# A decoder layer with a mixture of experts: the shared expert in groups of four blocks, the routing weights in two parts, the first mixer head in another order, x laid out by position

## The edit

- The shared expert goes by four groups of four blocks. For each group its 352 hidden columns are cut in three pieces (128, 128, 96), which makes twelve units. A unit's up matmuls have the weights stationary and 512 columns of x (four blocks) moving, so the hidden values come out already turned; they are split into three bf16 parts, and the matmuls down take bf16 weights, nine for each block of 256 columns, with two blocks' results in one bank of PSUM. ScalarE (ACT) and VectorE (DVE) do three operations of 512 columns each for a unit. The first unit's up matmuls stand in the mixer's last steps.
- The routing weights of the first twelve blocks are made earlier: the exponential by ACT, then a sum and one power by POOL. Those of the last four blocks stay on POOL, with two powers instead of three.
- The ranks use a sum over the one-hot rows of each earlier set (`hsum`) instead of a matmul for each row.
- x is transposed by the host to position, block, feature, and read so; two later loads of ACT's queue wait for a later piece of x.
- The first mixer head's two products are made one block earlier on POOL, its second convolution stands ahead of the last transpose of x1, and one copy stands ahead of the last block's normalised output.

```diff
+BG = 4
+SU = len(SP_) * B // BG
+SLOTS_H = 5
...
-        xp = [sb(f"xp{k}", [P, 3 * C, S], BF16) for k in range(RING)]
+        xq0 = sb("xq0", [P, RING, 3 * C, S], BF16)
+        xp = [xq0[:, k, :, :] for k in range(RING)]
+        XQ = RING * 3 * C * S // 2
+        xq = [xq0[:, :, :, :], roomy[:, E * 2 * D - 2 * D - XQ:E * 2 * D - 2 * D].bitcast(BF16).rearrange(
+            "p (o k s) -> p o k s", o=RING, k=3 * C)]
...
-        sw2s = sb("sw2s", [P, 3, D])
+        sw2s = sb("sw2s", [P, 3, D], BF16)
...
+        p_pair = [(p_kv, p_qs[:, 0, :]), (p_y[:, :], p_x2[:, :])]
+        p_mult = [p_t[:, :, :].rearrange("p g s -> p (g s)"), p_kv]
+        p_left = [p_8, p_qs[:, 0, :]]
...
+        p_z = [p_o[:, :], p_s]
...
-                sp.dma_start(xall[:, q * 4:q * 4 + 4, :], x_v[:, q * 4:q * 4 + 4, :]).then_inc(xall_in[q], 16)
+                sp.dma_start(xall[:, q * 4:q * 4 + 4, :], x[:, q * 4:q * 4 + 4, :]).then_inc(xall_in[q], 16)
...
-            def load_parts(b, k):
+            def load_parts(b):
+                g = b // BG
                 sp.wait_ge(parts_ready, b + 1)
-                if not (known(b) and b < RING):
-                    sp.wait_ge(sa_done, b - RING + 1)
-                sp.dma_start_transpose(xp[k][:, :, :], parts[:, one(b), 0:PARTS].rearrange("p o d -> p (o d)")
-                                       ).then_inc(xp_in[k], 16)
+                if g >= 2:
+                    sp.wait_ge(sa_done, 3 * (g - 1))
+                sp.dma_start_transpose(xq[g % 2][:, b % BG, :, :], parts[:, one(b), 0:PARTS].rearrange("p o d -> p (o d)")
+                                       ).then_inc(shp_in[g % 2], 16)
...
+                if h >= HEADS - BG - 1 and h < HEADS - 1:
+                    load_parts(h - (HEADS - BG - 1))
             for h in range(HEADS):
                 second(h, h % 2)
             load_x1(HEADS - 1, 1)
-            for b in range(RING):
-                load_parts(b, b)
             sp.wait_ge(prod_done, 2 * HEADS)
-            for b in range(RING, B):
-                load_parts(b, b % RING)
-                if b - RING < W2_PARTS:
-                    r = slice((b - RING) * E // W2_PARTS, (b - RING + 1) * E // W2_PARTS)
-                    sp.dma_start(w2s[:, r, :, :], w2[:, r, :, :]).then_inc(w2_in, 16)
+            for b in range(BG, 2 * BG):
+                load_parts(b)
+            for k in range(W2_PARTS):
+                r = slice(k * E // W2_PARTS, (k + 1) * E // W2_PARTS)
+                sp.dma_start(w2s[:, r, :, :], w2[:, r, :, :]).then_inc(w2_in, 16)
+            for b in range(2 * BG, B):
+                load_parts(b)
...
-                    sp.wait_ge(sa_done, B - RING + t + 1)
+                    sp.wait_ge(sa_done, SU - 3)
...
             convolve(0, 0, 0)
+            turn_x1(B - 2, 0)
             pe.wait_ge(shifted_ready, B)
             pe.wait_ge(p_ready, B)
             pe.wait_ge(res_ready, B)
+            convolve(0, 1, 0)
             turn_x1(B - 1, 1)
-            convolve(0, 1, 0)
...
-            def shared_up(b, j, part=None):
-                if part != 1:
-                    pe.wait_ge(xp_in[j], 16 + 16 * (b // RING) if known(b) else (b - j) * 4 + 16)
-                steps_up = [(q, c, k) for q in range(3) for c in range(C) for k in range(2)]
-                for q, c, k in steps_up if part is None else steps_up[part * 6:part * 6 + 6]:
-                    last = pe.matmul((p_a, p_b)[k], xp[j][:, q * C + c, :], sw13s[:, c, k * SI:(k + 1) * SI],
-                                     start=(q == 0 and c == 0), stop=(q == 2 and c == C - 1))
-                if part != 0:
+            def shared_up(u, lo=0, hi=12):
+
+                g, k = u // 3, u % 3
+                first, n = SP_[k]
+                if lo == 0:
+                    pe.wait_ge(shp_in[g % 2], 16 * BG * (g // 2 + 1))
+                    if u == 0:
+                        pe.wait_ge(prod_done, 2 * HEADS)
+                    elif u == 1:
+                        pe.wait_ge(logit_ready, HEADS)
+                        pe.wait_ge(x2T_ready, HEADS)
+                    else:
+                        pe.wait_ge(sh_ready, u - 1)
+                steps_up = [(q, c, m) for q in range(3) for c in range(C) for m in range(2)]
+                for q, c, m in steps_up[lo:hi]:
+                    last = pe.matmul(p_pair[u % 2][m][0:n, :], sw13s[:, c, m * SI + first:m * SI + first + n],
+                                     xq[g % 2][:, :, q * C + c, :], start=(q == 0 and c == 0), stop=(q == 2 and c == C - 1))
+                if hi == 12:
                     last.then_inc(sa_done, 1)
...
-                pe.wait_ge(hot_ready, g + 1)
+                if hi < HEADS:
+                    pe.wait_ge(hot_ready, g + 1)
+                else:
+                    pe.wait_ge(hot_in, g + 1)
                 if g == 0:
                     pe.wait_ge(prod_done, 2 * HEADS - 1)
-                    pe.matmul(p_rank[:, 0:1, :], cstb[:, B_STRI:B_STRI + P], hot[:, 0:1, :], start=True, stop=True)
-                for n in range(lo * TOP, min(hi * TOP, NB - 1)):
-                    pe.matmul(p_rank[:, n + 1:NB, :], cstb[:, B_ONES:B_ONES + P],
-                              hot[:, n:n + 1, :].to_broadcast([P, NB - 1 - n, E]), start=(n == 0), stop=False)
-                lo = max(lo * TOP, 1)
-                return pe.matmul(p_rank[:, lo:hi * TOP, :], cstb[:, B_STRI:B_STRI + P], hot[:, lo:hi * TOP, :],
-                                 start=False, stop=(hi == HEADS))
-
-            def count_of(lo, hi):
-
-                if lo == 0:
+                last = pe.matmul(p_rank[:, lo * TOP:hi * TOP, :], cstb[:, B_STRI:B_STRI + P], hot[:, lo * TOP:hi * TOP, :],
+                                 start=(g == 0), stop=False)
+                if hi < HEADS:
+                    pe.matmul(p_rank[:, hi * TOP:NB, :], cstb[:, B_ONES:B_ONES + P],
+                              hsum[:, g:g + 1, :].to_broadcast([P, NB - hi * TOP, E]), start=False, stop=False)
+                for n in range(lo * TOP, hi * TOP - 1):
+                    last = pe.matmul(p_rank[:, n + 1:hi * TOP, :], cstb[:, B_ONES:B_ONES + P],
+                                     hot[:, n:n + 1, :].to_broadcast([P, hi * TOP - 1 - n, E]),
+                                     start=False, stop=(n == NB - 2))
+                return last
+
+            def count_of(g):
+
+                if g == 0:
                     pe.wait_ge(parts_ready, TAIL)
-                for n in range(lo * TOP, hi * TOP):
-                    last = pe.matmul(p_count, cstb[:, B_ONES:B_ONES + P], hot[:, n, :], start=(n == 0), stop=(n == NB - 1))
+                if g < len(HOT_SETS) - 1:
+                    return pe.matmul(p_count, cstb[:, B_ONES:B_ONES + P], hsum[:, g, :], start=(g == 0), stop=False)
+                for n in range(HOT_SETS[g][0] * TOP, NB):
+                    last = pe.matmul(p_count, cstb[:, B_ONES:B_ONES + P], hot[:, n, :], start=False, stop=(n == NB - 1))
                 return last
...
             score(HEADS - 5, 1)
-            rank_of(0)
+            pe.wait_ge(ffn_in, 16 * 2)
+            shared_up(0, 0, 1)
             turn_back(HEADS - 1, 1)
             turn_x2(HEADS - 3, 1)
             score(HEADS - 4, 0)
-            pe.wait_ge(ffn_in, 16 * 2)
-            shared_up(0, 0, 0)
-            rank_of(1)
+            rank_of(0)
+            shared_up(0, 1, 2)
             turn_x2(HEADS - 2, 0)
             score(HEADS - 3, 1)
-            shared_up(0, 0, 1)
+            rank_of(1)
+            shared_up(0, 2, 5)
+            turn_x2(HEADS - 1, 1)
+            score(HEADS - 2, 0)
             rank_of(2)
-            score(HEADS - 2, 0)
-            count_of(0, HOT_SETS[2][1])
-            turn_x2(HEADS - 1, 1)
+            for g in range(3):
+                count_of(g)
             score(HEADS - 1, 1)
+            shared_up(0, 5, 8)
             rank_of(3)
-            count_of(*HOT_SETS[3])
+            count_of(3)
+            shared_up(0, 8, 10)
             rank_of(4)
-            count_of(*HOT_SETS[4]).then_inc(rank_done, 1)
...
+            count_of(4).then_inc(rank_done, 1)
+            shared_up(0, 10, 12)
+
+            def shared_down(g):
+                last_g = g == B // BG - 1
+
+                def block(i, ks):
+                    for k in ks:
+                        lo, n = SP_[k]
+                        u = 3 * g + k
+                        pe.wait_ge(sparts_ready, u + 1 if u < SU - 1 else SU + i // 2)
+                        for q in range(3):
+                            last = pe.matmul(p_z[i // 2][:, i % 2 * D:(i % 2 + 1) * D],
+                                             shp[u % SLOTS_H][0:n, q, i * S:(i + 1) * S], sw2s[0:n, k, :],
+                                             start=(k == 0 and q == 0), stop=(k == 2 and q == 2))
+                    return last
+                if g >= 1:
+                    pe.wait_ge(z0_ready, 2 * g - 1)
+                if not last_g:
+                    block(0, range(3))
```

(217 more changed lines are left out.)

59 lines of the change are left out of this document (16 added, 43 removed).

## What the kernel has to compute

```python
x = _layernorm(x + attn(x, ...))                      # 16 heads, keys and values masked by importance
x = _layernorm(x + xattn(ctx, ctx, x, ssm_kernel, D, 8))  # kv = k_i * v_j; convolved along l; times q; summed over i
x = _layernorm(x + ffn(x, gate_w, w1, w2, w3, sw1, sw2, sw3))

def _mlp(x, w1, w2, w3):
    a = x @ w1.T                                      # shared expert: 352 hidden columns, routed: 176
    b = x @ w3.T
    return (silu(a) * b) @ w2.T

scores = sigmoid(xf @ gate_w.T)                       # ffn, on 2048 tokens and 16 experts
topv, topi = top_k(scores, 2)
topv = topv / topv.sum(-1)                            # the routing weights
y = _mlp(xf, sw1, sw2, sw3) + sum_e _mlp(xf, w1[e], w2[e], w3[e]) * dw[:, e]
```

## The kernel as it stood

| | |
|---|---|
| time, median of three runs | 404.97 us (404.41 to 408.01) |
| profiled execution: its own time, and its span | 406.98 us, 405.1 us |
| 0 to 12 us: DMA share, rate | 0.73, 244 GB/s |
| 12 to 23 us: DMA share, rate | 0.97, 319 GB/s |
| 104 to 122 us (attention to mixer): PE busy, granted clock | 11.76 of 18 us, 0.81 |
| 204 to 214 us (end of the mixer): PE busy, granted clock | 9.54 of 10 us, 1.00 |
| 214 to 222 us (ranks and places): PE busy, granted clock | 6.91 of 8 us, 0.57 |
| 222 to 270 us (scatter, shared expert): PE busy, granted clock | 48.0 of 48 us, 1.00 |
| 270 to 275 us: PE busy | 2.79 of 5 us |
| 290 to 370 us (routed experts): PE busy | 77.42 of 80 us |

### One profiled run, no edit

One profiled execution on the slowest core, in us unless ns is written; L12 is line 12 of the kernel. 1 busy time (PEld: TensorE's weight loads), 2 busy tenths in 40 slices (PEclk: granted clock), 3 DMA queues, 4 the chain that ended last, 5 costly groups with the idle time before them and its releaser, 6 DMA issues.

```text
span 405.1 us, 7049 instructions
## 1 busy us (share of the span) xinstructions
PE 354.5 (87%) x2125; PEld 259.7 (64%) x2125; DVE 217.8 (54%) x622; ACT 175.9 (43%) x497; POOL 224.0 (55%) x358
## 2 busy tenths in 40 slices
PE   0789999899859999999998999996999999997670
PEld 0365578799737877888885777763666666664220
DVE  1910478788617777778756342222555555553080
ACT  0212445566532344433562222221677767765053
POOL 6300578677636666776527877760345445544182
PEclk9989999999969999999996999998999999998897
DMA  6950089811135344544232499647999889762693
GB/s 225 331 180 2 0 320 364 315 41 39 40 94 131 96 118 115 126 125 122 69 66 55 118 252 244 186 158 94 167 175 173 173 173 170 179 143 80 216 317 104
DMA packets 88907, 61.76 MB, mean 152 GB/s; under 512 B 60344, under 2 KB 82280, under 8 KB 88872
## 3 DMA queue, kind: packets, MB, share of 16 engines
q1 hardware_dynamic: 80472, 35.34, 39.0%
q0 software_dynamic: 6736, 22.84, 16.3%
q10 hardware_dynamic: 1664, 3.15, 2.2%
HBM read 22.48 MB, written 26.24 MB: 120 GB/s over the span
## 4 chain that ended last, share of the span: by engine, by line
PE 59%; POOL 15%; DMA 12%; issue 6%; DVE 4%; ACT 2%; SPq 1%; ACTq 0%; POOLq 0%
POOL xsd L1666 7%; PE p_t L859 7%; PE p_o L715 7%; PE p_k L837 6%; PE p_qs L837 6%; PE p_k L697 3%; DMA x1d<-x1r 3%; DMA xp<-xsd 3%; PE p_k L698 3%; PE p_k L699 3%; DMA xall<-in_x_dram 2%; PE p_qs L847 2%; PE p_k L574 2%; PE p_qs L616 2%; PE p_qs L647 2%
## 5 line engine op out<-in xcount | busy, mean ns | idle before, releaser
L1673 POOL DMA_INDIRECT ypd<-room,idw x47 | 45.1, 960 | 58.8 <-ACT room L1455 58.8
L859 PE MATMUL p_t<-roomy 88*128 x282 | 39.4, 276 | 1.5 <-ACT room L1455 1.5
L1666 POOL DMA_INDIRECT xsd<-w13room,pos x32 | 31.0, 967 | 9.7 <-issue 8.5
L1564 POOL TENSOR_TENSOR room<-ctxr 128x768 f32<-128x768 f32 x16 | 27.3, 1706 | 8.3 <-PE p_k L699 8.1
L1506 POOL TENSOR_TENSOR kbd<-shared_room,cst 128x512 f32<-128x512 f32 x16 | 16.7, 1049 | 25.2 <-ACT shared_room L1301 21.3
L859 PEld LDWEIGHTS p_t<-roomy 88*128 88x128 bf16 x282 | 26.6, 98 | 6.2 <-issue 2.3
L745 PE MATMUL p_qs<-sw13s,xp 128*128 128x352 bf16 x96 | 30.1, 324 | 0.0
L745 PE MATMUL p_k<-sw13s,xp 128*128 128x352 bf16 x96 | 30.0, 324 | 0.0
L837 PE MATMUL p_k<-w13room,xp 128*128 x144 | 26.4, 321 | 3.7 <-DMA xp<-xsd 3.2
L837 PE MATMUL p_qs<-w13room,xp 128*128 x138 | 25.2, 320 | 1.8 <-DMA xp<-xsd 1.1
L820 PE MATMUL p_o<-sw2s,shT 128*128 128x256 f32 (+1 forms) x96 | 24.1, 388 | 0.6 <-ACT shT L1431 0.6
(11 more groups left out here) (255 smaller groups left out, 908.9 us busy)
## 6 DMA issues: line engine op xcount, KB each, us to landing
xsd<-room POOLq DMA_DIRECT2D x3, 2352.0 KB, 15.2
w13room<-ypd SPq DMA_DIRECT2D x16, 256.0 KB, 5.6
ctxr<-in_ctx_dram SPq DMA_DIRECT2D x16, 192.0 KB, 3.0
w13room<-in_w_dram SPq DMA_DIRECT2D x16, 176.0 KB, 3.1
xsd<-room POOLq DMA_DIRECT2D x1, 2156.0 KB, 27.8
xall<-in_x_dram SPq DMA_DIRECT2D x4, 512.0 KB, 10.4
w13room<-in_xT_dram ACTq DMA_DIRECT2D x4, 512.0 KB, 5.1
toe<-kerd SPq DMA_DIRECT2D x16, 128.0 KB, 3.3
```

The source lines that it names most:

```text
L859: last = pe.matmul(p_ye, hp[j][:, q, k, :], w2s[:, bass.ds(e, 1), k, :].rearrange("p o n -> p (o n)"), start=(q == 0 and k == 0), stop=(q ...
L1564: last = g.tensor_tensor(part(o, 0, oc, (HB, 3), (1, HB)), part(k, 0, kc, (0, 3), (1, HB)), part(k, 0, kc, (B, 3), (1, HB)), ALU.mult)
L1666: g.indirect_dma_start(xsd, bass.IndirectOffsetOnAxis(pos[:, n:n + 1], 0), parts32[:, b, :], None).then_inc(scattered[k], 16)
L1673: g.indirect_dma_start(ypd, bass.IndirectOffsetOnAxis(idw[:, t, 0:1].bitcast(U32), 0), ys[k][:, :], None).then_inc(ys_stored[k], 16)
```

## On the chip

The kernel now needs 4.4% less time.

The changed kernel takes 387.75 us (median of four runs, 386.17 to 390.61) against 405.28 us of the kernel before (four runs), 0.9555 of it, 95% interval 0.9505 to 0.9605: 17.5 us less. The forecast was 393 us, with a range from 388 us, so the gain was larger than forecast. The profiled execution of the changed kernel took 390.61 us (span 388.8 us); that is above its median, so the two traces, whose spans differ by 16.3 us, show a little less than the medians.

The account below looks back on a forecast made before the run. The prediction took two paths ending together, POOL's routing weights with the scatter and PE's shared expert, to bound the kernel. Gains of 1.5 + 1.5 + 0 + 9 = 12 us from 405.28 us gave 393 us, range 388 to 399.

Parts of the forecast that it names:

- The start of the kernel: At the load of x: larger pieces in the load were estimated to save 1.5 us.
- The passage from attention to the mixer: Between attention and mixer: the reordered first head was to save 1.5 us, where PE idles 6 of 18 us.
- The end of the mixer: Mixer's last steps up to the last router scores: the prediction named no gain here, 0 us in its sum.
- The routing weights: Behind the last scores: about 3 us of powers remain, places set the scatter's start at 219.5 us, first routed tile 11 us earlier.
- both paths: Ahead of the first routed tile: scatter 11 us earlier and shared expert 8 us earlier, taken as 9 us together.
- The shared expert as a second path that ends with the scatter's: On PE ahead of the routed experts: must shrink too; from 217 us it ends at 265 us, 8 us earlier, PE bounding it.
- The way to slower: Shared expert's units: six ACT and DVE steps without overlap, twelve times 4.8 us, kernel end at 408 us; slower given 0.03.

## Afterwards

### Why the prediction was right in its direction and too small in its gain

The main cause of the measured 17.5 us (405.28 to 387.75 us) is the routing weights: 10 us of it with the other parts in place. With the weights alone put back as they were, the kernel takes 397.8 us against 387.75 us, and PE stands 12.6 us ahead of the first routed tile for want of the scatter. GpSimd starts the scatter as soon as the weights are there; from the last router scores that took 15.9 us before and takes 5.4 us now, and the matmuls of the last routed tile start 101 to 102 us behind the last scatter. The forecast of 393 us, 12 us less than before, fell short mainly by what it put at nothing, the end of the mixer (2.8 us), and by the passage into the mixer, which it had at half of its size (1.5 us for 2.8 us).

Point by point:

- **The start of the kernel, forecast as 1.5 us: right, in part by luck.** The gather matmuls of attention, which nothing but the load of x and the order of the loads moves, start at 21.0 to 21.6 us in the five traces with the new load and at 23.0 to 23.1 us in the three with the old one: 1.7 us between the traces of before and after. The size was an estimate without a row behind it, and no run changed the load alone.
- **The passage from attention to the mixer, forecast as 1.5 us: mis-sized.** It is worth 2.8 us between the traces of before and after, and 3 us between the means of four traces with the old and four with the new order. With the first head's order put back the kernel takes 392.02 us, which points the same way, though its interval overlaps with the changed kernel's. The forecast counted the reordered steps and not the clock: before, PE stood from 111 us to 115 us and then made the first head's convolution at a granted clock of 0.50, the 1.2 GHz level; now it makes it without a gap before it, at 1.00. The Trainium skill's page "TensorE: Matmul & The Clock Gate", Part 1, says that a gate passes half or all of the clock's pulses by how busy the engine has been. The trace agrees: 0.50 behind the standing, 1.00 without it. Behind a shorter standing, of 2.6 us ahead of the second head's convolution, the clock fell in the changed kernel's trace (0.63 from 116 to 120 us) and stayed at 1.00 in the trace with the shared expert put back.
- **The end of the mixer, left out of the sum: the step that failed.** The last scores come 7.3 us earlier, 4.5 us of that from the two points above, and 2.8 us from this stage, for which the forecast had nothing. It took the end of the mixer as it stood in the kernel before and placed the new scatter (219.5 us) and the new shared expert (217 us) on those times. The first set of ranks no longer stands ahead of the last turn-back on PE, which is worth 1.0 to 1.2 us; with ranks by rows and in their old place the stretch between first and last turn-back grew from 79.1 to 80.3 us. The other 1.8 us lie between the last turn-back and the last scores (9.1 to 7.3 us) and stayed when the ranks were put back (7.4 us). By the count of matmuls about half of them is PE's work on the shared expert in that stretch, twelve matmuls of 352 columns (1.8 us) before and four of 512 (0.9 us) now; with the new shared expert alone, where twelve of 512 stand there, the stretch grew by 0.8 us. The order of the last transpose is the likely cause of the rest, argued and not run.
- **The routing weights, forecast as 11 us at the first routed tile and taken as 9 us for both paths: near in size, in part by luck.** The scatter's start came 10.5 us nearer to the last scores, and the last routed tile 9.7 us nearer, where the forecast's sum had 9 us. The route to it was off: the forecast held that the places (the rows to which the tokens are scattered) would set the start of the scatter and that 3 us would do for the weights. POOL's work on the last weights takes 3.9 us (207.77 to 211.71 us), the powers of eight and of four elements to a partition 1.68 and 1.27 us instead of 1.4 and 0.7 us, and the weights are still ready last, 0.5 us behind the places. The 9 us were a middle between 11 us for the scatter and 8 us for the shared expert. What was measured is the scatter's path alone: 10.5 us, less 0.3 us for a longer scatter and 0.5 us between the last scatter and the last tile.
- **The shared expert as a second path that ends with the scatter's: wrong as it was put, and its duration right.** From the first matmul of its second unit it takes 48.3 us (208.55 to 256.89 us), where the forecast had 48 us. But both paths do not weigh alike. PE that ends the shared expert together with the scatter waits for the load of the first tile and then of the next ones: 98 us from the end of the shared expert to the last tile, before and after the change. With the first head's order put back these waits are 2.04, 0.85, 0.74, 0.73 and 0.85 us, 5.2 us in all, and the last tile comes after 97.8 us though all of these tiles run at full clock (1.06 to 1.07 us for six matmuls). So the half clock that one of the first tiles shows before and after the change (1.94 us for six) is not needed for the 98 us. PE that comes late finds tiles loaded and needs 92.9 us, as with the shared expert put back, or the weights changed alone. So before, the shared expert had 5.6 us to spare (273.4 + 92.9 = 366.3 against 371.9 us), though it ended 0.2 us behind the landing of the scatter. Alone it brought nothing: 407.45 us, 1.0058 of the kernel before (1.0032 to 1.0085). The weights alone brought 5.3 us of their 10, because PE's shared expert, now the later path, held the rest. With all but the shared expert changed the kernel takes 389.82 us, which by time cannot be told from 387.75 us; the trace puts the old shared expert's cost there at 1.8 us (103.5 instead of 101.7 us from the last scatter to the last tile). The largest part of the edit was thus worth some 2 us in the changed kernel, by either figure.
- **The way to slower, in which the six steps of ACT and DVE for each of the shared expert's twelve units run one after another without overlap: did not come.** From 222 to 250 us PE is busy 28.0 of 28 us at full clock, DVE 17.9 and ACT 11.4 us.

The terms, start, passage, end of the mixer, and from the last scores on: forecast 1.5 + 1.5 + 0 + 9 = 12 us; read at the last routed tile of the traces of before and after 1.7 + 2.8 + 2.8 + 9.7 = 17.0 us. The measured 387.75 us lies 0.25 us below the range of 388 to 399 us.

### What to carry to other kernels

Where two engines seem to end together ahead of a stage, ask what the late one costs and what the early one costs: a consumer that arrives after its loads makes up time in them, so of two paths that end within a microsecond one can have 5 us to spare. A cost read from the old trace has to be moved with everything ahead of it; go through each stage between the first edit and the place of the main one, including the few matmuls that change their place in the queue of the engine that is busy. A handful of tiny GpSimd powers between a router and its scatter can cost a lot, 13.8 us for three here; take as many of them as possible ahead of the last input.

### What the runs showed of the hardware

- POOL's power of 32, 16, 12, 8 and 4 elements to a partition took 5.43, 2.90, 2.30, 1.68 and 1.03 to 1.27 us: some 0.16 us for each element on top of 0.4 us ((5.43 - 1.03) / 28, and 1.03 less four of these).
- bf16 matmuls of 512 columns followed each other every 0.216 us at full clock (starts at 208.34, 208.55, 208.77 us with 128 columns of weights, at 211.96, 212.18, 212.40 us with 96), so the narrow third piece of the hidden columns cost PE as much as a full one.
- With the same passage into the mixer, and behind the same 2.6 us of standing PE, the second head's convolution fell to half clock in one trace and not in another: its third pair of 384-column matmuls took 1.48 us in the changed kernel's trace and 0.81 us in the trace with the shared expert put back.
